# Two graph layers on one core: scatters issued without staging buffers, and the second aggregation's waits keyed to each item's own chunk

### What is the reference?

```python
# x: (3125, 256); src, dst: (50000,), dst sorted; N = 3125
h = relu(layernorm(x))
# layer 0: two graph attentions over the same edges
z = h @ W1^T (4 heads of 64);  e = leaky(es[src] + ed[dst])
alpha = segment_softmax(e, dst)
m = segment_sum(alpha * z[src], dst);  h1 = elu(m)
z2 = h1 @ W2^T;  e2, alpha2 likewise (1 head)
x = x + segment_sum(alpha2 * z2[src], dst)
h = relu(layernorm(x))
# layer 1: batch norm, then sums over the edges in both directions, then gates
h = batchnorm(h) * gamma + beta
a_in  = segment_sum((h @ W_in + b_in)[src] * edge_weight, dst)
a_out = segment_sum((h @ W_out + b_out)[dst] * edge_weight_n2, src)
xi = concat(a_in, a_out) @ W_x2i + b_x2i;  hh = h @ W_h2h
out = x + gru_like(xi, hh, h)
```

### Which lines change?

The scatters no longer go through staging tiles in a loop: 168, 168 and 56 instructions are written out one behind the other, and read `back_at` and `back_w` directly. A new table gives, for every item, the number of groups of four chunks that must have landed for the chunk of that item; in the second aggregation SyncE counts the groups as they land, and TensorE waits once in four items for the number of the last of the four. The first four row loads of the first softmax go to ScalarE's queue. GpSimd clears the sums of the first aggregation, ahead of its wait for the clearing of `back`. The stores of the normed h all go to ScalarE's queue. Some scratch tiles share memory.

```diff
         def items(...):
+                c(v.tensor_scalar(slot[:], jcol[:], 0.25, -0.45, ALU.mult, ALU.add))
+                c(v.tensor_scalar(slot[:], slot[:], ROUND, ROUND - 1.0, ALU.add, ALU.subtract))
+                c(v.tensor_copy(four_i[:], slot[:]))
...
         def edge_softmax(...):
                 def load(n, b, r):
+                    if layer == 1 and isinstance(n, int) and n < WAYS:
+                        return
...
+            if layer == 1:
+                @block.scalar
+                def _(act):
+                    for n in range(WAYS):
+                        nc.scalar.dma_start(rows_l[:, n, :], rows_of(row_local, n)).then_inc(s_rows[n], 16)
+                        nc.scalar.dma_start(rows_o[:, n, :], rows_of(row_other, n)).then_inc(s_rows[n], 16)
...
         def aggregate_heads(...):
-                dve.wait_ge(table_read, 32)
-                nc.vector.memset(into, 0.0)
-                dve.drain().then_inc(s_zeroed, 1)
                 dve.wait_ge(s_zeroed, 1)
...
         def aggregate_one(...):
+            @block.sync
+            def _(sp):
+                for n in range(0, EC, 4):
+                    sp.wait_ge(s_rows[n % R // 4], 64 * ((EC - 1 - n % R) // R + 1) + n // R * 64 + 64)
+                    sp.sem_inc(s_fours, 1)
...
                 def product(n, k, r):
+                    if k % 4 == 0:
+                        pe.wait_ge(s_fours, pe.value_load(it_d["lands"][0:1, bass.ds(n + 3, 1)], min_val=1, max_val=EC // 4))
...
-                    landed(pe, n, k, r, 64 * ((EC - 1 - k) // R + 1))
...
         def send_back(block, first, last):
-                def half(g, r, h, first_use):
...
-                    nc.gpsimd.tensor_copy(stage_bp[:, h, :], back_at[:, bass.ds(at, HALF_B)]).then_inc(s_stage, 1)
-                    nc.gpsimd.tensor_copy(stage_bw[:, h, :], back_w[:, bass.ds(at, HALF_B)]).then_inc(s_stage, 1)
...
+                for n in range(first, last):
+                    nc.gpsimd.indirect_dma_start(back, bass.IndirectOffsetOnAxis(ap=back_at[:, n:n + 1], axis=0),
+                                                 back_w[:, n:n + 1], None).then_inc(s_back, 16)
...
                 spread_rows(pool, ahead)
+                nc.gpsimd.memset(acc[0:TN, :], 0.0).then_inc(s_sums_clear, 1)
                 firsts_out(pool)
...
-                for i in range(PARTS):
-                    sp.wait_ge(s_n, 2 * PARTS + i + 1)
-                    store_part(sp, i, 0, 64)
                 sp.wait_ge(s_sent, 1)
...
-                    for lo, hi in ((64, 112), (112, TN)):
+                    for lo, hi in ((0, 64), (64, 112), (112, TN)):
                         store_part(nc.scalar, i, lo, hi)
```

More of the change, by code:

```diff
@@ L31 @@
 BP = EC // 4
-HALF_B = 28
 DUMP = NT * 128 * NB * TN
@@ L40 @@
 EPS = 1e-5
-assert EC % (2 * HALF_B) == 0 and EC % 8 == 0 and BP <= 128 and DUMP + EP < 1 << 24
+assert EC % 8 == 0 and BP <= 128 and DUMP + EP < 1 << 24
 assert R % SEL == 0 and SEL % 13 == 0 and NI % R == 0 and EC >= R
@@ L196, in build @@
         row_other = dram("row_other", (NI * CH,), BF16)
-        tile_tab, slot_tab = dram("tile_tab", (NI,), I32), dram("slot_tab", (NI,), I32)
+        tile_tab, slot_tab, land_tab = (dram(k, (NI,), I32) for k in ("tile_tab", "slot_tab", "land_tab"))
         edge_tab = dram("edge_tab", (2, IP))
@@ L225, in build @@
         back_w = sb("back_w", [128, EC])
-        stage_bp = sb("stage_bp", [128, 2, HALF_B], I32)
-        stage_bw = sb("stage_bw", [128, 2, HALF_B])
         first_i = sb("first_i", [128, NB - NT + 1], I32)
@@ L236, in build @@
         it_d["slots"] = sb("dst_slots", [1, NI], I32)
+        it_d["lands"] = sb("dst_lands", [1, NI], I32)
         chunk_ix = sb("chunk_ix", [128, EC], I32)
@@ L389, in items @@
         def items(block, scope, name, recs, counts, it):
-            t25 = [sb(f"{name}_b{i}", [128, NT], F32, scope) for i in range(8)]
+            t25 = [t[:, i * NT:(i + 1) * NT] for t in (incl, off) for i in range(4)]
             start, end, sc, ec, n, ib, dl, tmp = t25
@@ L399, in items @@
             slot_i = sb(name + "_slot_i", [IP, IQ], I32, scope)
+            four_i = sb(name + "_four_i", [IP, IQ], I32, scope)
             rows = rec_all[0:IP, :].rearrange("p (q n) -> p q n", q=IQ)
@@ L404, in items @@
             loc_b = place[0:IP, 0:IQ * CH // 2].bitcast(BF16).rearrange("p (q s) -> p q s", q=IQ)
-            lo_b = sb(name + "_lo_b", [IP, IQ, CH], BF16, scope)
+            lo_b = place_i[0:IP, 0:IQ * CH // 2].bitcast(BF16).rearrange("p (q s) -> p q s", q=IQ)
             prev = sb(name + "_prev", [IP, 2], F32, scope)
@@ L504, in spread_rows @@
                 pool.dma_start(slot_tab.rearrange("(p q) -> p q", q=IQ), slot_i[:]).then_inc(s_t, 16)
+                pool.dma_start(land_tab.rearrange("(p q) -> p q", q=IQ), four_i[:]).then_inc(s_t, 16)
                 pool.wait_ge(s_rw, 1)
@@ L511, in spread_rows @@
                 between(0)
-                pool.wait_ge(s_t, 32)
+                pool.wait_ge(s_t, 48)
                 pool.dma_start(it["tiles"][:], tile_tab.rearrange("(o n) -> o n", o=1)).then_inc(s_tl, 16)
                 pool.dma_start(it["slots"][:], slot_tab.rearrange("(o n) -> o n", o=1)).then_inc(s_tl, 16)
+                pool.dma_start(it["lands"][:], land_tab.rearrange("(o n) -> o n", o=1)).then_inc(s_tl, 16)
                 pool.wait_ge(s_ed, 32)
@@ L522, in _ @@
             def _(sp):
-                sp.wait_ge(s_tl, 64)
+                sp.wait_ge(s_tl, 80)
             def turn(pe):
@@ L733, in load @@
                     sp.dma_start(rows_o[:, b, :], rows_of(row_other, n)).then_inc(s_rows[b], 16)
-                staggered(sp, NG, ((load, 0),), ways=WAYS)
+                if layer > 1:
+                    staggered(sp, NG, ((load, 0),), ways=WAYS)
+                else:
+                    with sp.Fori(1, NG // WAYS) as i:
+                        for b in range(WAYS):
+                            load(i * WAYS + b, b, i)
+            if layer == 1:
[4 more added lines that the diff above has]
+                        nc.scalar.dma_start(rows_o[:, n, :], rows_of(row_other, n)).then_inc(s_rows[n], 16)
             @block.vector
@@ L935, in add_item, with aggregate_heads @@
             nc.vector.tensor_tensor(o, o, bank[k % 4][0:TN, 0:W], ALU.add).then_inc(s_added, 1)
-        def aggregate_heads(block, scope, name, table, matches, late, table_read):
-            s_scaled_act, s_scaled_dve, s_sel, s_product, s_added, s_zeroed, s_turn = (
-                sem(name + k) for k in ("_half", "_use", "_sel", "_mm", "_add", "_z", "_turn"))
+        def aggregate_heads(block, scope, name, table, matches, late, s_zeroed):
+            s_scaled_act, s_scaled_dve, s_sel, s_product, s_added, s_turn = (
+                sem(name + k) for k in ("_half", "_use", "_sel", "_mm", "_add", "_turn"))
             HH = HEADS // 2
@@ L1030, in aggregate_one @@
         def aggregate_one(block, scope, name, table, W, before, stored):
-            s_sel, s_product, s_added, s_zeroed, s_turn = (sem(name + k) for k in ("_sel", "_mm", "_add", "_z", "_turn"))
+            s_sel, s_product, s_added, s_zeroed, s_turn, s_fours = (sem(name + k) for k in ("_sel", "_mm", "_add", "_z", "_turn", "_fours"))
             into = acc[0:TN, 0:NT * W]
@@ L1231, in aggregate @@
                 end_stage()
-        part1, part2, ROUNDS = 3, 6, EC // (2 * HALF_B)
+        part1, part2 = 168, 336
         GROUPS = EC // 4
@@ L1237, in build @@
         EARLY = GROUPS - len(STEPS) * (NI // R - 1)
-        assert EARLY * 4 >= part1 * 2 * HALF_B and EC * 4 - EARLY * 16 + 16 <= 1024 and EARLY * 16 <= 1024
+        assert EARLY * 4 >= part1 and EC * 4 - EARLY * 16 + 16 <= 1024 and EARLY * 16 <= 1024
         def back_cells(block, scope, s_index):
@@ L1469, in send_back @@
         def send_back(block, first, last):
-            s_stage, s_turn = sent[0:2]
-            s_free = sent[2:4]
             @block.gpsimd
             def _(pool):
-                def half(g, r, h, first_use):
-                    if not first_use:
-                        pool.wait_ge(s_free[h], r * (16 * HALF_B) + first * 16 * HALF_B)
-                    at = (g * 2 + h) * HALF_B
-                    nc.gpsimd.tensor_copy(stage_bp[:, h, :], back_at[:, bass.ds(at, HALF_B)]).then_inc(s_stage, 1)
-                    nc.gpsimd.tensor_copy(stage_bw[:, h, :], back_w[:, bass.ds(at, HALF_B)]).then_inc(s_stage, 1)
[L1483 to L1500, removed]
+                for n in range(first, last):
+                    nc.gpsimd.indirect_dma_start(back, bass.IndirectOffsetOnAxis(ap=back_at[:, n:n + 1], axis=0),
+                                                 back_w[:, n:n + 1], None).then_inc(s_back, 16)
         def norm_step(act, n, b, flow):
@@ L1540, in build @@
         block = chain.enter_context(nc.Block())
-        s_norm, s_cells, s_late, s_wt, s_landed, s_index = (sem(k) for k in (
-            "norm", "cells", "late_cells", "w_trans", "landed", "index"))
```

(13 more changed lines are left out.)

### What does the profiler show before the change?

How to read it: one execution, slowest core, us unless ns; L and a number is a source line. 1 busy time by engine, 2 the same in 40 slices (tenths; PEclk the granted TensorE clock), 3 DMA queues, 4 the chain that set the end, 5 groups by cost and what they waited for, 6 DMA issues and landing times. The chain is left out here.

```text
span 2395.9 us, 38839 instructions
## 1 busy us (share of the span) xinstructions
PE 1646.1 (69%) x8812; PEld 1182.8 (49%) x8813; DVE 1519.9 (63%) x4441; ACT 412.6 (17%) x1747; POOL 1658.3 (69%) x1732
## 2 busy tenths in 40 slices
PE   4547763666666756464655555564599999999985
PEld 3326661343333334353443333343477877877852
DVE  5749987666666666587655555557555555555556
ACT  4200003554444454100000000002100000000013
POOL 3747777777777777777777777777476666666632
PEclk9655555778877778655777777777799999999999
DMA  8997850333333321595333333321555655556523
GB/s 341 320 378 158 160 99 17 94 100 101 100 102 102 102 80 29 150 229 144 105 105 105 106 106 106 105 85 45 158 195 178 202 168 198 187 174 202 167 90 121
DMA packets 135810, 342.26 MB, mean 143 GB/s; under 512 B 39040, under 2 KB 53470, under 8 KB 126897
## 3 DMA queue, kind: packets, MB, share of 16 engines
q1 hardware_dynamic: 60944, 172.61, 23.7%
q0 software_dynamic: 71664, 159.88, 23.0%
q10 hardware_dynamic: 3088, 8.56, 1.2%
HBM read 275.69 MB, written 65.22 MB: 142 GB/s over the span
## 5 line engine op out<-in xcount | busy, mean ns | idle before, releaser
L1700 POOL DMA_INDIRECT ring<-z_tab,chunk_ix x784 | 763.1, 973 | 243.4 <-issue 224.2
L1116 POOL DMA_INDIRECT ag_rowb<-h_tab,ag_ixb x416 | 400.8, 963 | 184.2 <-issue 114.8
L1486 POOL DMA_INDIRECT back<-stage_bw,stage_bp x392 | 404.8, 1033 | 133.1 <-issue 122.3
L935 DVE TENSOR_TENSOR acc<-acc,bank 125x261 f32 (+1 forms) x832 | 351.3, 422 | 146.9 <-PE bank L1083 140.2
L1083 PE MATMUL bank<-ring,ag_selb 128*125 x832 | 296.1, 515 | 206.1 <-DMA ring<-z_tab,chunk_ix 130.0
L1020 PE MATMUL bank<-ag_scl,ag_selb 128*125 128x261 f32 x832 | 300.9, 497 | 181.7 <-DVE acc L935 155.7
L2123 PE MATMUL bank<-hb,block_in 125*125 125x257 f32 (+2 forms) x1400 | 363.0, 380 | 19.6 <-DMA block_in<-back 19.6
L1083 PEld LDWEIGHTS bank<-ring,ag_selb 128*125 128x125 f32 x832 | 199.3, 254 | 302.9 <-issue 265.2
L1178 DVE TENSOR_TENSOR acc<-acc,bank 125x256 f32 x416 | 175.3, 421 | 230.2 <-PE bank L1211 229.1
L1020 PEld LDWEIGHTS bank<-ag_scl,ag_selb 128*125 128x125 f32 x832 | 176.2, 236 | 276.3 <-DVE ag_selb L984 181.0
L2123 PEld LDWEIGHTS bank<-hb,block_in 125*125 125x125 f32 (+2 forms) x1400 | 262.2, 187 | 63.3 <-DMA block_in<-back 20.5
(11 more groups left out here) (328 smaller groups left out, 1672.9 us busy)
## 6 DMA issues: line engine op xcount, KB each, us to landing
block_in<-back SPq DMA_DIRECT2D x25, 1750.0 KB, 9.6
back<-w_all SPq DMA_DIRECT2D x42, 1024.0 KB
es_shared<-row_local SPq DMA_DIRECT2D x104, 256.0 KB
es_shared<-row_other SPq DMA_DIRECT2D x104, 256.0 KB
ring<-z_tab,chunk_ix POOLq DMA_INDIRECT x784
ag_rowb<-h_tab,ag_ixb POOLq DMA_INDIRECT x416, 3.4
back<-stage_bw,stage_bp POOLq DMA_INDIRECT x392
gate_tab<-base_res SPq DMA_DIRECT2D x25, 250.0 KB
```

The costliest lines, as they stand in the source:

```text
L935: nc.vector.tensor_tensor(o, o, bank[k % 4][0:TN, 0:W], ALU.add).then_inc(s_added, 1)
L1116: nc.gpsimd.indirect_dma_start(rows[:, k % RB, 0:D], None, table, bass.IndirectOffsetOnAxis(ap=ix[:, k:k + 1], axis=0)).then_inc(s_rows[k ...
L1486: nc.gpsimd.indirect_dma_start(back, bass.IndirectOffsetOnAxis(ap=stage_bp[:, h, k:k + 1], axis=0), stage_bw[:, h, k:k + 1], None).then_in ...
L1700: nc.gpsimd.indirect_dma_start(ring[:, n % R, 0:D], None, table, bass.IndirectOffsetOnAxis(ap=chunk_ix[:, n:n + 1], axis=0)).then_inc(s_ro ...
```

### How fast was the old version?

| | us |
|---|---|
| median of 3 runs | 2402.15 (2401.11 to 2407.02) |
| the profiled execution | 2397.64 |
| its span | 2395.9 |
| GpSimd busy (69% of the span) | 1658.3 |
| TensorE busy (69%) | 1646.1 |
| VectorE busy (63%) | 1519.9 |
| 784 gathers of the two aggregations, GpSimd, mean 973 ns | 763.1 |
| 392 scatters, GpSimd, mean 1033 ns | 404.8 |
| first aggregation's sums cleared (VectorE, at 398.31) | 5.50 |
| an indirect DMA's idle time ahead of it on GpSimd, in a run of them | 0.30 |

### What was predicted before the run?

The prediction took GpSimd's issue of indirect DMAs to set the pace of both aggregations. The last gather about 12 us earlier and 20 from the tail made about 32, giving 2370 us, between 2359 and 2384.

### Faster or slower?

The kernel now needs 0.81% less time.

| | before | changed |
|---|---|---|
| median, us | 2403.0 (2401.11 to 2407.02, 4 runs) | 2385.49 (2382.09 to 2386.7, 4 runs) |
| ratio | | 0.9919 (95% interval 0.9901 to 0.9937) |
| the profiled execution / its span, us | 2397.64 / 2395.9 | 2386.7 / 2384.9 |

The change makes the kernel 17.5 us faster by the medians, a little over half of the 32 that were forecast.

A forecast was written before the change was run, and what follows sets the result against it.

The forecast's parts named there:

- Each item waiting for its own chunk takes 20 us from the tail: Second aggregation's end: about 4 items remain instead of 24, next stage some 6 us after last chunk's landing, 20 us gained.
- GpSimd sets the pace, and what leaves its order is gained: Both aggregations: indirect DMAs at about 1.27 us each set the pace; VectorE's or ScalarE's savings are mostly hidden.
- Twelve halves at 0.9 us and two loop turns, about 17 us: Staging of the 336 scatters ahead of the last gather: twelve halves of 28 cost some 11 us, two loop turns 6.
- The softmax's earlier start and the clearing taken from VectorE are both hidden: First softmax: starting before 175.84 and VectorE losing its clearing of 5.5 us are both hidden behind the scatters.
- The rows delay the clearing by up to 5 us: Before the scatters: 2 MB of softmax rows share the DMA engines with the back table's clearing, delaying it up to 5 us.
- The last scatters end near 1670, and the block load can follow them at once: End of the batch-norm stage: last scatters end near 1670 us and the block load follows at once.
- The batch norm takes as long as now: Stage behind the second aggregation: VectorE's batch norm keeps its length.
- The last layer's first product moves to 1684, and the last layer keeps its length: Last layer: first product moves from 1716.18 to about 1684 us, the layer's length unchanged.

### Why the time fell, and by half of what was forecast

**The main cause.** Two chains run from the last gather to the last layer: the batch norm's, through VectorE, ScalarE and the stores of h, and GpSimd's, through the last 56 scatters, their landing and the drain at the stage's end. Before the change the batch norm's ended last, at 1709.0 us, and GpSimd's at 1700.7. The item-wise waits let the batch norm begin some 21 us sooner after the last gather, and that gather came 6.4 us earlier. Now GpSimd's chain ends last, at 1696.6, against 1690.8: the stage's end moved by 12.4 us, which are the 8.3 that lay between the two chains and the 4.1 by which GpSimd's became shorter. So the tail's gain was cut at what GpSimd's chain left. With the old waits put back, the stage ended with the batch norm's chain again (SyncE 1703.9, GpSimd's drain 1689.0). Leaving the 56 scatters out took the kernel from 2385.5 to 2371.4 us (14 us; 11 by the ratios to the kernel before), with the stores on one queue as in the changed kernel; but there the stores also let SyncE go 9.3 us earlier, so this sum is not the price of GpSimd's chain alone. And the item-wise waits alone, in the kernel before, gave 4.0 us (ratio 0.9987) of the 21 that they take from the tail: GpSimd had to be made shorter too.

**"Each item waiting for its own chunk takes 20 us from the tail": right.** From the last gather's start to the batch norm it was 29.9 us and is 8.5. With the old waits put back it was 30.3, and only 3.7 us of the gain of 17.5 were left.

**"GpSimd sets the pace, and what leaves its order is gained": right.** With the staging tiles and loops put back the last gather came 7.7 us later and the kernel took 2393.5 us, 8 more.

**"Twelve halves at 0.9 us and two loop turns, about 17 us": too large, by the loop turns.** From a portion's first instruction (a copy before, a scatter now) to the first gather behind it GpSimd saved 6.1 us in the first (233.5 to 227.4) and 4.3 in the second (229.9 to 225.7), 10.4 in all. The step that failed was to charge the gap of 3.9 us to the loop. The written-out scatters have gaps of 6.0 and 5.5 us where nothing turns, and without the longest gap of each the two portions save 15 us, more than the 11 of the halves. In all ten traces the longest gap of a portion, 2.3 to 7.1 us, lies ahead of the same scatter (the 114th and the 282nd), with loops and without; it goes with the place in GpSimd's order, and why is open. The Trainium skill, "Runtime: NRT & Kernel Launch", section "Instruction fetch mechanics", says that an engine's sequencer fetches its instructions in blocks of 16 KiB through a DMA queue of its own, even in straight-line code, and that crossing a block's end is mostly hidden. Such fetches would stand in the traces as packets of the instruction queues; in the changed kernel none moved from 320 to 333 us or from 1015 to 1034, so nothing shows that these gaps are fetches.

**"The softmax's earlier start and the clearing taken from VectorE are both hidden": wrong for the first, to the good.** VectorE's first item of the first aggregation moved from 405.33 to 399.62, GpSimd's waits for VectorE in the gathers fell from 8.5 to 2.7 us, and the first aggregation's portion of GpSimd's order from 474.5 to 470.0 (408.27 to 882.76; 409.68 to 879.68). With the first row loads back on SyncE's queue, and the clearing still GpSimd's, the portion was 473.4 and the waits 8.1. The portion was 466.8 to 470.4 us in the seven traces with the early rows and 473.2 to 474.5 in the three without. So the earlier rows give some 3.4 of the 4.5 us, and the clearing was hidden but for about 1.

**"The rows delay the clearing by up to 5 us": the scatters started 6.3 us later.** With the rows back on SyncE's queue they started at 178.8, still 2.8 later than before, and the time did not fall. In the kernel before with the item-wise waits and their table alone they started at 181.0, though its rows are where they were. So part of the delay is not the rows'; the clearing's first issue was already later in both (23.4 and 23.1, as 23.0 in the changed kernel, instead of 21.5). The rows did land earlier: VectorE began at 171.6 instead of 175.8, though the clearing ran on to 182; with the rows back on SyncE's queue it began at 179.2, behind the clearing. The Trainium skill, "DMA: Bandwidth & Descriptors", section "Queues, rings and completion order", says that each DMA engine takes turns between its queues, a packet at a time; by that rule rows of another queue pass part of the clearing. This trace agrees: from 165 to 175 us ScalarE's queue moved 1.07 MB beside 3.01 MB of SyncE's.

**"The last scatters end near 1670, and the block load can follow them at once": the step that cost the most.** The last scatter's instruction ended at 1679.5, as the last gather was 6 us later than thought and the 56 scatters took 81.8 us (79.9 before), one of them 7.2 (7.6 before). They had landed 8.1 us after that, at 1687.6. The block loads did follow at once. But the last layer's stage waits for every engine, and then came GpSimd's drain, 8.87 us, which stood in the trace before as well, beneath the stores, and was left out of the sum. The Trainium skill, "DMA: Bandwidth & Descriptors", section "Anatomy of one DMA — SWDGE (gpsimd) path", states about 2.0 us of fixed time for one DMA from GpSimd; here it was 6.7 us from the end of the last scatter's instruction to its landing even with no store of h yet issued (1673.4 to 1680.1, with the item-wise waits undone; the first store came at 1682.4), and the measurement decides.

**"The batch norm takes as long as now": too short for the chain.** From its start to VectorE's drain it was 70.0 us and is 72.2; up to SyncE's release, behind the stores, 76.2 and 85.8. GpSimd's chain covers this, but the 27.9 us by which the batch norm starts earlier would have given no more than 18.2 (1709.0 to 1690.8) had GpSimd been through in time and all else stayed. With the last 56 scatters left out the two were 69.8 and 77.0 us.

**"The last layer's first product moves to 1684, and the last layer keeps its length": the wrong mark.** The first product moved by 17.3 us, the end of the trace by 11.0. Counted from the last layer's first indirect DMA the layer took 684.2 us before and 685.7 after, and 684.2 to 687.5 in all ten traces; counted from its first product 679.7 and 686.0, since before the change that product stood 19.65 us waiting for its block, and the layer made up for it.

**What stays open.** Why GpSimd's drain takes 8.87 us, and why the stores took longer to land: in the changed kernel their last 0.2 MB moved from 1685 to 1690 us, behind 0.73 MB in the 5 us before. When SyncE waited for the landing in GpSimd's place, the drain ended 13.2 us after the last scatter's instruction and 4.3 sooner, but the median stayed at 2385.4 us. Also open is how much of the later front belongs to the change: its scatters start at 178.8 to 184.5 us in the nine traces with the new table, and at 176.0 in the one trace without it.

### What carries over to other kernels?

Shortening the chain that ends last pays only down to the next one. Before pricing it, write down when every engine arrives at the next barrier, with the landing of its last DMA and its drain, which the busy times leave out: the smallest margin (8.3 us here, 1709.0 less 1700.7) bounds the gain at that barrier, and a change that also shortens the second chain adds to it. And a gap beside a loop is not the loop's until the same code without it has been seen to lack it.

### What did the runs show of the hardware?

- GpSimd's drain at the close of the stage took 8873 ns in eight of the ten traces, to the nanosecond, wherever it followed a wait for the scatters to land, from 1680.1 us in one to 1697.0 in another. Without that wait it ended 13.2 us after the last scatter's instruction (1678.24 + 0.97 to 1692.4).
- A scatter of 128 single words, 0.97 us on GpSimd, had landed, for the engine that waited, 6.7 to 9.5 us after its instruction had ended, in eight traces (the last scatter of each).
- Fifteen stores of 3.2 MB moved at about the same rate on one queue (200 GB/s from 1670 to 1680 us in the changed kernel) and split over two (194 GB/s in the same stretch with a share put back on SyncE's queue), and the time was the same: 2385.5 and 2385.2 us.
- The longest gap amid GpSimd's scatters, 2.3 to 7.1 us, came ahead of its 150th and of its 678th indirect DMA in all ten traces, whether the scatters were looped or written out.
